# Local attention of the last layer as one stream of 16 four-head steps, and single-head products in the first top-k batch

**Profiler page.** One profiled execution on the slowest core, in us unless ns is written; L12 is line 12 of the kernel. 1 busy time (PEld: TensorE's weight loads), 2 busy tenths in 40 slices (PEclk: granted clock), 3 DMA queues, 4 the chain that ended last, 5 costly groups with the idle time before them and its releaser, 6 DMA issues.

```text
span 3846.4 us, 44953 instructions
## 1 busy us (share of the span) xinstructions
PE 3421.2 (89%) x16432; PEld 1750.3 (46%) x16432; DVE 2031.8 (53%) x4482; ACT 1584.8 (41%) x2671; POOL 616.9 (16%) x550
## 2 busy tenths in 40 slices
PE   7899898998899998999988998788789999999996
PEld 4333444333555555444344334466564444444444
DVE  3555454562121222466544664144447899898982
ACT  1444444443211121344544444122225567566562
POOL 1000000000000000000000000000003346455464
PEclk8999999998899998899999999787777589888798
DMA  2000000000100001000000000200000000000000
GB/s 91 6 6 1 1 1 6 1 1 30 76 1 5 5 8 72 0 6 6 1 1 1 6 1 1 101 1 0 0 0 12 1 6 1 6 1 6 1 1 11
DMA packets 11417, 46.55 MB, mean 12 GB/s; under 512 B 1376, under 2 KB 5728, under 8 KB 9568
## 3 DMA queue, kind: packets, MB, share of 16 engines
q1 hardware_dynamic: 10656, 42.00, 3.0%
q0 software_dynamic: 576, 2.10, 0.2%
HBM read 42.00 MB, written 2.10 MB: 11 GB/s over the span
## 4 chain that ended last, share of the span: by engine, by line
PE 70%; DVE 11%; ACT 8%; POOL 5%; issue 5%; DMA 1%; another core or an unknown queue 0%; DVEq 0%; SPq 0%; POOLq 0%; ACTq 0%
PE S L1179 13%; PE O L1193 6%; PE A L1697 5%; PE S L1508 4%; ACT pT L739 3%; PE A L1156 3%; PE T L1707 3%; PE S L1431 2%; PE S L1156 2%; PE T L1515 2%; PE T L1290 2%; PE T L1234 2%; DVE tmp L2086 2%; PE T L1280 2%; DVE tmp L2104 2%
## 5 line engine op out<-in xcount | busy, mean ns | idle before, releaser
L739 ACT ACTIVATE pT<-S 128x512 f32<-128x512 f32 x1024 | 558.1, 596 | 921.7 <-PE S L1179 920.6
L1898 DVE TENSOR_REDUCE negmax<-S 128x1 f32<-128x512 f32 x512 | 353.3, 690 | 720.1 <-PE A L1156 569.4
L598 POOL TENSOR_TENSOR pn<-probs 128x512 f32<-128x512 f32 x256 | 325.0, 1273 | 411.1 <-ACT probs L917 404.8
L1179 PE MATMUL S<-W 32*128 32x512 f32 x1024 | 347.2, 659 | 48.9 <-ACT pT L739 47.4
L1179 PE MATMUL S<-stk 32*128 32x512 f32 x1024 | 345.6, 645 | 46.5 <-ACT pT L739 44.8
L1898 DVE TENSOR_REDUCE negmax<-A 128x1 f32<-128x512 f32 x512 | 348.2, 680 | 0.0
L1156 PE MATMUL S<-stk 32*128 32x512 f32 x512 | 306.0, 679 | 12.7 <-DVE negmax L1898 5.5
L1156 PE MATMUL A<-stk 32*128 32x512 f32 x512 | 306.0, 679 | 0.0
L1156 PE MATMUL S<-W 32*128 32x512 f32 x512 | 293.0, 652 | 5.3 <-issue 4.1
L1156 PE MATMUL A<-W 32*128 32x512 f32 x512 | 293.8, 654 | 0.0
L1515 PEld LDWEIGHTS T<-ident,pn 128*128 128x128 f32 x1024 | 128.5, 162 | 247.9 <-issue 170.5
(11 more groups left out here) (355 smaller groups left out, 5985.1 us busy)
## 6 DMA issues: line engine op xcount, KB each, us to landing
W<-in_w SPq DMA_DIRECT2D x4, 2048.0 KB, 12.9
cx<-in_ctxT SPq DMA_DIRECT2D x12, 512.0 KB, 3.7
W<-in_w SPq DMA_DIRECT2D x1, 4358.0 KB, 14.4
W<-in_w SPq DMA_DIRECT2D x1, 3328.0 KB, 16.5
stk<-in_pw SPq DMA_DIRECT2D x2, 1536.0 KB, 6.6
W<-in_w SPq DMA_DIRECT2D x1, 3072.0 KB, 15.0
stk<-in_pw SPq DMA_DIRECT2D x1, 2304.0 KB, 9.0
x_all<-in_x SPq DMA_DIRECT2D x4, 512.0 KB, 14.7
```

The costliest lines, as they stand in the source:

```text
L598: pool.tensor_tensor(pn[:, i % 3, :], probs[:, i % 2, :], probs2[:, i % 2, :], ALU.subtract).then_inc(pn_ready.handle, 1)
L739: act.activation(hT[:, i % 8, :], S[i % 2][:, :], ACT.Exp, scale=QSC).then_inc(exp_ready.handle, 1)
L1179: mm(S[i % 2][:, :], k[rows(r), g, t * P:(t + 1) * P], q[rows(r), g, :], start=True, stop=True).then_inc(second_psum.handle, 1)
L1898: dve.tensor_reduce(negmax[:, gg % 2, t, row:row + 1], F[i % 2][:, :], AX.X, ALU.max, negate=True).then_inc(max_ready.handle, 1)
```

**Timings so far.**

- median of three runs: 3858.11 us
- profiled execution: 3848.22 us, span 3846.4 us
- PE (TensorE matmul) busy: 3421.2 us, 89%
- PEld (weight load): 1750.3 us, 46%
- DVE (VectorE): 2031.8 us, 53%
- ACT (ScalarE): 1584.8 us, 41%
- POOL (GpSimd): 616.9 us, 16%
- chain that ended last: PE 70%, DVE 11%, ACT 8%, POOL 5%, issue 5%
- mean granted TensorE clock: 0.893 of full speed

**Computes.**

```python
# last layer (16 heads of 16 channels, WIN = 128, SHIFT = 64, TOPK = 16)
m = silu(mod) @ w_ada + b_ada                      # nine rows: shift, scale, gate x 3
h = ln(x) * (1 + sc_msa) + sh_msa
qkv = roll(h @ w_qkv + b_qkv, -SHIFT, axis=1)      # local attention: 4 windows of 128 tokens
scores = einsum('bnqhd,bnkhd->bnhqk', q, k) / sqrt(16)
o = einsum('bnhqk,bnkhd->bnqhd', softmax(scores), v)
x = x + (roll(o, SHIFT, axis=1) @ w_so + b_so) * g_msa
h = ln(x) * (1 + sc_mca) + sh_mca                  # top-k cross attention over 512 context rows
top_s, top_i = top_k(q2 @ k2 / sqrt(16), 16)       # softmax over the 16 largest scores of a row
x = x + (softmax(top_s) @ v2[top_i] @ w_co + b_co) * g_mca
h = ln(x) * (1 + sc_mlp) + sh_mlp                  # gated feed-forward
x = x + (silu(a) * b @ w_m2 + b_m2) * g_mlp
```

**Patch.** The loop over batches of the local attention becomes one stream of 16 steps, each of one batch and one group of four heads. Projections of the next batch and the output of an earlier one are placed between the steps, with a second set of query and key tiles in `hid`. A step makes the scores twice: first with queries on the partitions (banks F), from which only the negated row maximum is taken; four transposes turn the maxima into rows, which are added to a spare row of the query tile; two steps later the scores are made again with keys on the partitions (banks S), now less the maximum, so that the exponential goes straight to the products. The transposes of probabilities, the subtraction and the copies are gone. The two kinds of scores are issued in turn, on different row groups; the products of four heads are issued in turn, on four column groups, as one group. In the top-k stream the products of the first 64 tiles are made for one head at a time, right behind each tile, instead of four heads together; the other batches keep the old form.

```diff
+SINGLE = TILES
+BLOCKS = B * H // G
...
+        local_sets = [(qT, kT), (hid[:, 0:4, :], hid[:, 4:8, :])]
...
+                def exponential(s, r):
+                    i = G * s + r
+                    if s >= 2 and r == 0:
+
+                        act.wait_ge(pv_done.handle, pv_done.before(L, s - 1))
+                    act.wait_ge(second_psum.handle, second_psum.before(L, i + 1))
+                    act.activation(hT[:, i % 8, :], S[i % 2][:, :], ACT.Exp, scale=QSC).then_inc(exp_ready.handle, 1)
+
+                def sums_out(s):
+                    act.wait_ge(pv_done.handle, pv_done.before(L, s + 1))
+                    if s >= 2:
+
+                        act.wait_ge(tok_psum.handle, tok_psum.before(L, s - 1))
+                    act.activation(ous[:, s % 2, :], O[:, :], ACT.Copy).then_inc(ou_ready.handle, 1)
...
+                for u in range(-3, BLOCKS + 6):
+                    b, c, s = u // 4, u % 4, u - 2
+                    for half in range(2):
+                        if 0 <= s < BLOCKS:
+                            exponential(s, 2 * half)
+                            exponential(s, 2 * half + 1)
+                        if half == 0:
+                            if c == 2 and b + 1 < B:
+                                masked(b + 1, 1, k_psum, k_ready)
+                            if c == 3 and b + 1 < B:
+                                values(b + 1)
+                        else:
+                            if c == 0 and 0 <= b - 2 < B:
+                                attended(b - 2)
+                            if c == 1 and 1 <= b + 1 < B:
+                                rolled_out(b + 1)
+                            if c == 3 and b + 1 < B:
+                                masked(b + 1, 0, q_psum, q_ready)
+                            if 0 <= u - 3 < BLOCKS:
+                                sums_out(u - 3)
...
+                def scores(u, s, half):
+
+                    pairs = (2 * half, 2 * half + 1)
+                    if 0 <= s < BLOCKS:
+                        if half == 0:
+
+                            pe.wait_ge(mrow_ready.handle, mrow_ready.before(L, s + 1))
+                        if s or half:
+                            pe.wait_ge(exp_ready.handle, exp_ready.before(L, G * s + 2 * half))
+                    if 0 <= u < BLOCKS:
+                        if u or half:
+                            pe.wait_ge(max_ready.handle, max_ready.before(L, G * u + 2 * half))
+                        if half == 0:
+                            pe.wait_ge(q_ready.handle, q_ready.before(L, u + 1))
+                            pe.wait_ge(k_ready.handle, k_ready.before(L, u + 1))
+                    for v in range(NT):
+                        blk = slice(v * P, (v + 1) * P)
+                        for j in pairs:
+                            if 0 <= s < BLOCKS:
+                                q, k = local_sets[s // 4 % 2]
+                                x = mm(S[j % 2][:, blk], k[rows(j), s % 4, blk], q[rows(j), s % 4, blk], start=True, stop=True)
+                                if v == NT - 1:
+                                    x.then_inc(second_psum.handle, 1)
+                            if 0 <= u < BLOCKS:
+                                q, k, r = *local_sets[u // 4 % 2], rows((j + 2) % G)
+                                x = mm(F[j % 2][:, blk], q[r, u % 4, blk], k[r, u % 4, blk], start=True, stop=True)
+                                if v == NT - 1:
+                                    x.then_inc(first_psum.handle, 1)
+
+                def max_rows(g):
+
+                    pe.wait_ge(max_ready.handle, max_ready.before(L, G * (g + 1)))
+                    if g >= 4:
+
+                        pe.wait_ge(tok_ready.handle, tok_ready.before(L, g - 3))
+                    elif g:
+                        pe.wait_ge(mrow_ready.handle, mrow_ready.before(L, g))
+                    for t in range(NT):
+                        x = pe.transpose(T[0][:, t * P:(t + 1) * P], negmax[:, g % 2, t, :], ident[:, :])
+                    x.then_inc(mrow_psum.handle, 1)
+
+                def products(s):
+
+                    b, g = s // 4, s % 4
+                    if s:
+                        pe.wait_ge(ou_ready.handle, ou_ready.before(L, s))
+                    if g == 0:
+                        pe.wait_ge(v_ready.handle, v_ready.before(L, 2 * b + 2))
+                    pe.wait_ge(exp_ready.handle, exp_ready.before(L, G * s + G))
+                    for v in range(NT):
+                        blk = slice(v * P, (v + 1) * P)
+                        for r in range(G):
+                            x = mm(O[rows(r), blk], vzs[b % 2][:, v, head(G * g + r), :], hT[:, (G * s + r) % 8, blk], start=True, stop=True)
+                    x.then_inc(pv_done.handle, 1)
+
+                def tokens(g):
+
+                    pe.wait_ge(ou_ready.handle, ou_ready.before(L, g + 1))
+                    pe.wait_ge(mrow_ready.handle, mrow_ready.before(L, min(g + 4, BLOCKS)))
+                    if g + 4 > BLOCKS:
+                        pe.wait_ge(tok_ready.handle, tok_ready.before(L, g))
+                    for t in range(NT):
+                        x = pe.transpose(T[0][:, t * P:(t + 1) * P], ous[:, g % 2, t * P:(t + 1) * P], ident[:, :])
+                    x.then_inc(tok_psum.handle, 1)
...
+                for u in range(-3, BLOCKS + 6):
+                    b, c, s = u // 4, u % 4, u - 2
+                    for half in range(2):
+                        scores(u, s, half)
+                        if half == 0:
+                            if 0 <= u - 3 < BLOCKS:
+                                products(u - 3)
+                            if 0 < u <= BLOCKS:
+                                max_rows(u - 1)
+                            if c == 0 and 0 <= b - 2 < B:
+                                attended(b - 2)
+                            if 0 <= u - 4 < BLOCKS:
+                                tokens(u - 4)
+                            if c == 1 and 1 <= b + 1 < B:
+                                ln_turn(b + 1)
+                            if c == 3 and b + 1 < B:
+                                queries(b + 1)
+                        else:
+                            if c == 0 and 0 <= b - 2 < B:
+                                project_out(b - 2)
+                            if c == 1 and b + 1 < B:
+                                keys(b + 1)
+                            if c == 2 and b + 1 < B:
+                                values(b + 1)
...
+                def product(p, g, t, r, k):
+                    m = NT * g + t
+                    return mm(O[rows(r), t * P:(t + 1) * P], vzs[p % 2][:, k, head(G * (g % 4) + r), :], hT[:, (G * m + r) % 8, k * P:(k + 1) * P],
+                              start=k == 0, stop=k == NT - 1)
 
                 def products(m):
                     p, g, t = m // 16, m // NT, m % NT
@@ -1524,9 +1761,20 @@
                         pe.wait_ge(v_ready.handle, v_ready.before(L, 2 * p + 2))
                     for k in range(NT):
                         for r in range(G):
-                            x = mm(O[rows(r), t * P:(t + 1) * P], vzs[p % 2][:, k, head(G * (g % 4) + r), :], hT[:, (G * m + r) % 8, k * P:(k + 1) * P],
-                                   start=k == 0, stop=k == NT - 1)
+                            x = product(p, g, t, r, k)
                     x.then_inc(pv_done.handle, 1)
+
+                def one_product(j):
+                    p, g, t, r = j // TILES, j // 16, j % 16 // G, j % G
+                    pe.wait_ge(pT_act.handle, pT_act.before(L, j + 1))
+                    if j % 16 == 0 and g:
+                        pe.wait_ge(ou_ready.handle, ou_ready.before(L, g))
+                    if j % TILES == 0:
+                        pe.wait_ge(v_ready.handle, v_ready.before(L, 2 * p + 2))
+                    for k in range(NT):
+                        x = product(p, g, t, r, k)
+                    if r == G - 1:
+                        x.then_inc(pv_done.handle, 1)
...
-                ln_read(3, B - 1, 1)
+                pe.wait_ge(out_read.handle, out_read.before(3, 2 * B))
                 pe.wait_ge(w_rest.handle, w_rest.before(3, 1))
-                pe.wait_ge(vz2_ready.handle, vz2_ready.before(3, 2))
                 for i in range(-TILES - 4, (B + 1) * TILES):
                     p, c = i // TILES, i % TILES
                     if 0 <= i + LEAD < B * TILES:
                         scores(i + LEAD)
                     if 0 <= i - LAG < B * TILES:
                         transposes(i - LAG)
-                    if i >= 8 and i % G == 0 and (i - 8) // G < B * 16:
+                    if 0 <= i - 5 < SINGLE:
+                        one_product(i - 5)
+                    if i >= 8 and i % G == 0 and SINGLE // G <= (i - 8) // G < B * 16:
                         products((i - 8) // G)
...
                     ln_read(L, None, 1)
                     soft_layer(L)
                     continue
```

(227 more changed lines are left out.)

34 lines of the change are left out of this document (16 added, 18 removed).

**After the run.** Run time went down by 3.8%.

The changed kernel takes 3712.14 us (median of four runs, 3704.76 to 3713.61), the kernel before 3855.95 us over the four runs of that comparison: a ratio of 0.9622, 95% interval 0.9603 to 0.9641, or 3.8% less.

The account below looks back on a forecast made before the run. TensorE was taken to set the time where the change acts. About 138 us saved in the local stage and five in the first top-k batch made 143 less: 3715 us, 8 times in 10 between 3650 and 3795.

Parts of the forecast that it names:

- main step: Local stage: four-head steps in one stream over the batches take it from 363 to 225 us, saving about 138.
- The sum: Local stage: 120 us for 16 steps, half of the other 45 per batch kept, 15 for low clock: 225 us.
- The mis-sized term: Local stage: a step of four heads needs about 7.5 us, from scores, products, transposes and one exposed pair of maxima.
- 4.7 to 7.0 in the sum: TensorE work in a four-head step: 2.3 to 4.6 us of scores, 1.08 of products, 1.32 of transposes.
- 1.4 were allowed: Local stage, each four-head step: one exposed pair of maxima, 1.4 us.
- the forecast's five: First top-k batch: 225 us taken, five less than the 230 before, despite the single products' added work.
- The price of the added work: First top-k batch: single products add 64 x (1.06 - 0.27), about 50 us of full-clock TensorE work.
- The way to a slower kernel: TensorE stays at 1.2 GHz; local stage about 300 us, first top-k batch about 350, kernel 3915; slower 0.05.

**Why the prediction was right.**

The time was forecast at 3715 us and came out at 3712, a ratio of 0.9622 [0.9603, 0.9641]. Its main step holds, that four-head steps in one stream shorten the local stage by some 130 us. That the figures agree to 3 us is partly luck: two terms were off in opposite senses (too much saved by the four-head steps, too little in the first top-k batch), and seven other runs of the kernel before lay between 3844 and 3865 us.

**The main cause is the local stage.** It was forecast to go from 363 to 225 us, 138 less. Between the layer-norm transposes that open it and those that open the top-k stage it went from 368.2 to 241.0 us, 127 less, of a span that shrank by 135. With the new local stage alone, and the top-k products left as they were, the kernel took 3717.6 us against 3851.5 before: 134 of the 139 us that the whole change gives against that median.

**It was right that the new heads cost TensorE less although the scores are made twice.** TensorE's busy time in the stage fell from 304.9 to 179.1 us, at a mean clock of 0.77 and 0.80. A step's scores were forecast at 2.3 to 4.6 us; at the full clock each half of a step, four banks on four row groups (quarters of the array's rows), took 1.18 us, so 2.4 a step: four banks together take the time of one, 1.15. Products of four heads, on four column groups, took 1.08 us as forecast, against 4.24 one after the other; the products of the stage fell from 79.1 to 22.9 us. The Trainium skill, page "TensorEngine Tiling (Array Packing)", section "Key Properties", says that different tiles can load weights and multiply in parallel; here four matmuls start within 0.02 us of each other. That issue in turn over the row groups is needed for the scores was shown by issuing them one bank after the other: the stage took 288 us, 47 more, with TensorE busy 242 us against 179. What the products in fours and the transposes that are gone are worth by themselves was not run.

**The heads were credited with too much, the overlap about rightly.** The sum took 64 us from the heads (from 4 x 46 to 120) and 90 from the rest of each batch (4 x 45 halved), and gave 15 back for the low clock. With the same four-head steps run batch by batch the stage took 326 us: the form alone saves 42. Letting layer norm, projections, drain and output of one batch run among the steps of others saves 85 more, and is the larger part when added second. The mis-sized term is the step: forecast at 7.5 us, it took 12 when run batch by batch (48.3 us for the four steps of the first batch). TensorE's work in it was priced about rightly: 8.9 us busy a step at a clock of 0.61 would be some 5.4 at the full clock, an estimate from these two numbers, against 4.7 to 7.0 in the sum. The low clock, and 3.2 us a step in which TensorE was idle where 1.4 were allowed, made the rest. In the stream the gaps are partly filled: TensorE is idle 62 of 241 us at a mean clock of 0.80, against 92 of 326 us at 0.66. Of the 85 us, 30 are idle time and 56 the same 1920 matmul instructions done in less busy time. How the stream would do with the old heads was not tried, so part of the 85 us may belong to the two together.

**The single products nearly cancel in the whole kernel, as forecast, but not within the first batch.** The forecast was 225 us for the first top-k batch in place of 230, a saving of five; the 230 reached 31 us into the second batch. Between first scores and first scores it fell from 200.9 to 183.3 us. With the products of four heads together again it was 198.0 us at a granted clock of 0.66; with the single ones 183.3 at 0.96. The second batch then gave 8.6 us back (209.8 us at 0.93 against 218.4 at 0.91), and the kernel gains about 5 us in all, 3717.6 against 3712.1, which the intervals of the two ratios do not separate from nothing. That this is the forecast's five is luck, since it is the rest of 15 gained and 9 lost. The price of the added work was the wrong term: the single products took 60.5 us of TensorE's busy time in place of 24.5, but the same scores and transposes took 112 in place of 158, at the higher clock.

**The clock is behind it, at least in part.** With the products together, but each tile's transposes made twice, 64 times 0.66 us more work and nothing gained by it, the first batch went from 198 to 191 us and its clock from 0.66 to 0.84. The Trainium skill, "TensorE: Matmul & The Clock Gate", section "What's actually happening", says that the gate follows how busy the engine has been; that the clock rises with more work agrees, but the busy share that the profile shows does not tell the two apart, 96% at 0.66 (190.1 of 198.0 us) and 95% at 0.84 (182.2 of 191.0). Whether the rest, from 191 to 183 us, comes from still more work or from the order of the products stays open. So does the second batch's loss: it took 209.8 to 214.2 us in the three kernels with all products in fours, and with the single ones 218.4 us at 0.91, 218.5 at 0.91 behind the local stage run batch by batch, and 212.3 at 0.94 behind the one with scores bank by bank.

**The way to a slower kernel did not come.** It needed TensorE at 1.2 GHz in both stretches, which would show as 0.5; they ran at 0.80 and 0.96.

**What to carry to other kernels.**

When small matmuls on quarter arrays replace serial work, count what several of them cost together, and count apart what a stage spends between its batches: here the cheaper form was worth 42 us by itself and the stream over batches 85 more. A cheaper form run with gaps can give part of its gain back as idle time and low clock, as here, where a step priced at 7.5 us took 12; so price a step with its waits and at the clock that a stretch with such gaps was granted, and put the projections of one batch among the steps of another. A gain inside one stretch is checked against the next: the single products made one batch 15 us shorter and the following one 9 us longer.

**What the runs showed of the hardware.**

Adding 42 us of useless transposes, counted at the full clock, made a stretch 7 us shorter, its granted clock rising from 0.66 to 0.84, while TensorE's busy share stayed at 95 to 96%. Scores issued bank by bank, the four windows of one bank on one row group and then those of the next on another, still ran partly two at once: the first record of the later bank starts at 2640.89 us, ahead of the sixth of eight of the bank issued before it, at 2640.99. So four banks took 2.82 us at the full clock, between the 1.18 of issue in turn and the 4.6 of four banks by themselves. And identical top-k code took 218.4 us at 0.91 or 212.3 at 0.94 for its second batch, behind two different local stages; the first two batches together differ by only 2 us (401.7 and 399.7).
